# A four-layer graph network on one core: a new order of TensorE's work in the first layer, and products stored with the summed index innermost

## The chip, the core and the metric

The kernel runs on one core of one Trainium2 chip. Its time is the device time of one execution in microseconds. The core has a matrix engine (TensorE, PE in the profile, with its weight loads as PEld), three engines for elementwise work (VectorE or DVE, ScalarE or ACT, GpSimd or POOL) and a queue that issues transfers (SyncE or SP). Each engine works through its own instructions in order; between engines, order is kept by semaphores.

## The reference

There are 3,125 nodes with 16 features and 103,125 directed edges, sorted by destination. Four layers follow one another, each on `h = relu(layernorm(x))`, each added to `x`. Cut to what matters here:

```
layer 0 (3 rounds):                       # "first layer", rounds 0, 1, 2
    e_in = concat(X[dst], X[src])
    msgs = mlp3(e_in)                     # 32 -> 9 -> 9 -> 9, relu between
    m    = segment_sum(msgs, dst)
    X    = mlp3(concat(X, m))             # 25 -> 9 -> 9 -> 16
layer 1:  w = (edge_attr_4 @ enet_w.T + enet_b) as [e, i, o]
          msg[e, o] = sum_i v[src][e, i] * w[e, i, o];  mean over dst, + v @ root, batch norm
layer 2:  the same kind of product with edge_attr_8 (8 attributes and a bias); sum over src
layer 3:  outer products of node features with sums of neighbours
```

## The kernel before, in words

The edges are cut into 816 tiles of 128; eight tiles make a group, so every pass over the edges has `NG` = 102 groups, and two groups make a pair. A group's edges lie on the 128 partitions. The kernel has a short prologue, then six passes: rounds 0, 1 and 2 of layer 0 (`message_round`), and one pass each for layers 1, 2 and 3. Small dense steps lie between them.

`skewed(eng, stages)` writes each engine's order by hand. `stages` is a list of (lag, stage); at step s the engine runs, in the order of the list, each stage for group s minus its lag. All waits are semaphores between these stages; most buffers are double (group modulo 2).

In a round of layer 0, TensorE's order at step s is, in the kernel before:

1. `window_turns`, on even groups only: it loads a register with the window's first node (`start_of`, L321), then one small matmul (L769) turns 128 columns of a transposed table into `bank[0]`. ScalarE copies them to `win` (`window_copies`, L1160).
2. `z_of` for group s-2 (L899): the second matrix of the edge network, two fp32 passes. It needs `tT`, ScalarE's copy (L1105) of what `turns` wrote.
3. `window_scatters` for group s-4 (L758 a one-column lead where one-hots are loaded, L808 eight matmuls): the segment sum.
4. `rest_gathers` (L750, 16 matmuls of 128x126): the source side of the four last tiles of the group, by one-hot matmuls.
5. `window_gathers` (L733, four matmuls for each of `more[b]` further tiles; L790, 16 short matmuls for the destination side from `win`). All its waits stand ahead of its first matmul.
6. `turns` for group s-1 (L880): transposes `gs`, which VectorE made (L1476).

The source side of a group's eight tiles has three ways: `ND0[b]` tiles are fetched by GpSimd's indirect transfers (L604, one per tile, from a table in DRAM), `MORE[b]` by L733 and four by L750. `b` is the group's number modulo 2. VectorE reduces what L750 and L733 wrote (L1457, L1467), adds the fetched tiles and the destination side (L1476), makes the one-hots of the source side (L1434), adds window sums (L1565) and makes the low halves of the parts (L1521).

Round 0 alone also makes one-hots that the later rounds load from DRAM: VectorE makes `ohX` (L1443) and, as the last thing of its step, `ohm` for group s-3 (L1450). ScalarE, right behind the copy `tT` of a group (L1105), narrows that group's `ohX` to 8 bits (L1108), and VectorE's L1443 waits for the narrowed one of two groups earlier, since the buffer is shared:

```
wait_reuse(eng, s_xg, 0, g, 1)
wait_reuse(eng, s_x8, 0, g, 1)
eng.tensor_scalar(oh[0][b][:, 0, :], bc[0][b][:, :], part_f[:, 0:1], None, ...
```

In layers 1 and 2, TensorE makes `y` (L917) for each edge: `k` = 5 or 9 matrices of 16 outputs. ScalarE copies the last one (the bias, L1143) into `yw`; VectorE multiplies the others by the edge's attributes into `yw` (`message`, L1511, 256 products in one instruction, two of them for a group in layer 1 and four in layer 2), and then sums over k (L1514). In layer 1 VectorE's order is: one-hots (L1434), `message` for group s-2, then `select16` for group s-1 (L1457, twice), which releases TensorE's transpose of `gx` (L880), ScalarE's copy, and the next `y`.

## Time and profile before

| | |
|---|---|
| median of 3 runs | 3315.16 us (3314.28 to 3328.69) |
| the profiled execution | 3341.52 us, span 3339.4 us |
| mean granted TensorE clock | 0.89 of full |
| PE busy | 2675.7 us (80% of the span) |
| DVE busy | 2431.1 us (73%) |
| POOL busy | 1655.7 us (50%) |
| ACT busy | 895.7 us (27%) |

The shares are means over passes with different limits. By the times of the first and last instructions of each kind, round 0 takes 136 to 604 us of the span, round 1 661 to 1053, round 2 1105 to 1499, layer 1 1552 to 2152, layer 2 2194 to 2827 and layer 3 2856 to 3278. PE's two clock levels are 2.4 GHz (1.0) and 1.2 GHz (0.5).

### The profile page before, as it was taken

The page shows a single profiled execution, that of the slowest core. Times are in us where ns is not written, and L with a number is a line of the kernel's source. Part 1 is how long each engine was busy: PE and PEld are TensorE (multiplying, and loading weights), DVE is VectorE, ACT ScalarE, POOL GpSimd, SP SyncE. Part 2 cuts the span into 40 slices and gives each one's busy share as a digit, 9 for nine tenths or more (in the row PEclk, how much of TensorE's full clock was granted, in tenths as well). Part 3 has the DMA queues.
Part 4 walks back from the last instruction along what each step waited for, and adds up shares of the span by engine and source line. Part 5 has one row for each costly group of instructions (what it writes and reads, how often), then busy time and mean ns, then how long its engine had stood idle before and what let it go on. Part 6 is the DMA issues. An engine that isn't in the chain of part 4 may idle for free. (4 is left out here: it accounts for less than half of the span.)

```text
span 3339.4 us, 91383 instructions
## 1 busy us (share of the span) xinstructions
PE 2675.7 (80%) x26869; PEld 2064.4 (62%) x26870; DVE 2431.1 (73%) x6623; ACT 895.7 (27%) x2869; POOL 1655.7 (50%) x2047
## 2 busy tenths in 40 slices
PE   0488888688887788885777777679999999799997
PEld 0466777577776677774555555456666666566666
DVE  3688888455554555555666666679999998899995
ACT  0266566322222222221111111122222222111111
POOL 2366666276764567764766676435555555000000
PEclk9878777687998779997888889789999999899997
DMA  6355555344543445541222222100000000011110
GB/s 74 80 153 153 152 154 155 74 112 107 121 118 78 92 106 120 120 113 35 50 49 50 49 50 49 34 18 20 22 20 20 22 20 18 26 31 31 31 31 7
DMA packets 303123, 231.10 MB, mean 69 GB/s; under 512 B 107212, under 2 KB 289996, under 8 KB 303052
## 3 DMA queue, kind: packets, MB, share of 16 engines
q1 hardware_dynamic: 251700, 222.59, 23.3%
q0 software_dynamic: 38560, 7.06, 4.9%
q10 hardware_dynamic: 12792, 0.55, 0.4%
q8 instruction: 39, 0.64, 0.1%
q14 instruction: 32, 0.26, 0.0%
HBM read 201.91 MB, written 28.11 MB: 69 GB/s over the span
## 5 line engine op out<-in xcount | busy, mean ns | idle before, releaser
L604 POOL DMA_INDIRECT g<-table_b,rows x765 | 773.8, 1012 | 209.6 <-issue 209.3
L857 PE MATMUL bank<-ohm,ohY 128*112 128x456 f16 x3264 | 670.8, 358 | 33.1 <-DVE ohY L1538 30.2
L857 PEld LDWEIGHTS bank<-ohm,ohY 128*112 128x112 f16 x3264 | 415.1, 130 | 244.2 <-DVE ohY L1538 32.4
L582 POOL TENSOR_TENSOR ohY<-parts,q7d 128x896 f16<-128x896 f16 x204 | 344.6, 1710 | 349.5 <-DVE parts L1528 349.5
L1550 DVE TENSOR_SCALAR ohm<-iota_m,m4s 128x456 f16<-128x456 f16 x1632 | 441.0, 422 | 21.2 <-PE bank L857 18.6
L604 POOL DMA_INDIRECT gx<-table_h,rows x408 | 391.6, 960 | 116.4 <-issue 115.8
L750 PE MATMUL bank<-tabB,ohY 128*128 128x126 f16 x4896 | 428.5, 249 | 5.7 <-DVE ohY L1434 3.6
L917 PE MATMUL bank<-bd_y,tT 128*128 128x288 f32 (+1 forms) x1224 | 400.5, 467 | 4.0 <-ACT tT L1093 3.8
L1511 DVE TENSOR_TENSOR yw<-bank,ea 128x256 f32<-128x256 f32 x612 | 244.8, 423 | 217.8 <-ACT yw L1143 203.7
L750 PEld LDWEIGHTS bank<-tabB,ohY 128*128 128x128 f16 x4896 | 365.4, 109 | 44.9 <-issue 21.5
L1514 DVE TENSOR_REDUCE msg<-yw 128x128 f32<-128x640 f32 (+1 forms) x204 | 342.8, 1681 | 7.0
L1457 DVE TENSOR_REDUCE g<-bank 128x36 f32<-128x504 f32 x306 | 206.8, 676 | 152.1 <-PE bank L750 151.0
L790 PE MATMUL bank<-win,ohX 128*128 128x9 f16 (+1 forms) x8160 | 284.9, 169 | 0.0
L917 PEld LDWEIGHTS bank<-bd_y,tT 128*128 128x128 f32 x1224 | 231.0, 202 | 77.0 <-issue 12.5
L790 PEld LDWEIGHTS bank<-win,ohX 128*128 128x128 fp8e4 (+1 forms) x8160 | 258.9, 97 | 3.1
L1105 ACT ACTIVATE tT<-bank,sc 72x128 f32<-72x128 f32 x306 | 111.1, 363 | 548.1 <-PE bank L880 526.4
L1538 DVE TENSOR_TENSOR ohY<-parts,q7d 128x896 f16<-128x896 f16 x204 | 231.0, 1263 | 0.0
L598 POOL TENSOR_TENSOR rows<-work,ones_i 128x8 int32<-128x8 int32 x204 | 44.6, 219 | 357.3 <-DMA table_b<-AB 136.5
L899 PE MATMUL bank<-bd_e,tT 73*128 73x72 f32 x612 | 147.4, 326 | 91.8 <-ACT tT L1105 85.1
L1151 ACT ACTIVATE parts<-msg,sc 128x128 f16<-128x128 f32 x204 | 83.7, 410 | 484.8 <-DVE msg L1514 484.8
L1143 ACT ACTIVATE yw<-bank 128x32 f32<-128x32 f32 (+1 forms) x612 | 126.4, 207 | 307.1 <-PE bank L917 307.1
L750 PEld LDWEIGHTS bank<-tabH,ohY 128*128 128x128 f16 x1632 | 174.6, 108 | 55.2 <-issue 40.2
(249 smaller groups left out, 3685.6 us busy)
## 6 DMA issues: line engine op xcount, KB each, us to landing
ohX<-onehots_x SPq DMA_DIRECT2D x408, 128.0 KB
ohX<-onehots_m SPq DMA_DIRECT2D x306, 128.0 KB
bcX<-rel_dst SPq DMA_DIRECT2D x102, 256.0 KB
bcY<-lo_src SPq DMA_DIRECT2D x103, 171.0 KB
bcY<-lo_src SPq DMA_DIRECT2D x103, 142.5 KB
onehots_x<-ohX SPq DMA_DIRECT2D x102, 128.0 KB
onehots_m<-ohX SPq DMA_DIRECT2D x102, 128.0 KB
g<-table_b,rows POOLq DMA_INDIRECT x765
```

Source lines behind the costliest of these rows:

```text
L582: ins = eng.tensor_tensor(spread7[b][:, :, p, :, :], parts[b][:, :, p * F:(p + 1) * F].unsqueeze(2).broadcast_to([128, GT, Q7, F]), q7s[:, ...
L604: eng.indirect_dma_start(dst[b][:, t, :], None, tab[:, :], bass.IndirectOffsetOnAxis(at[:, b, t:t + 1], 0)) \
L750: mm = eng.matmul(bank[k][:, t * HI * f:(t + 1) * HI * f], oh[1][b][:, c, at * 128:(at + 1) * 128], view[:, p, c, :, :], start=(c == 0 and ...
L790: mm = eng.matmul(bank[b][:, t * f:(t + 1) * f], from_x[:, t * 128:(t + 1) * 128], win[pair[1]][:, p * f:(p + 1) * f], start=p == 0, stop= ...
L857: mm = eng.matmul(acc[p][0:Q7 * F, 0:SPAN7], spread7[b][:, t, p, :, :].rearrange("p q f -> p (q f)"), ohm[b][:, t, 0:SPAN7], start=first a ...
L899: eng.matmul(ybank[b][:, 0:k], tT[b][0:k + 1, :], bd_e[0:k + 1, :, :].rearrange("p t o -> p (t o)"), start=True, stop=True).then_inc(s_z, 1)
L917: eng.matmul(to[c % len(to)][:, 0:per * k * F], tT[b][:, :], w[:, c * per:(c + 1) * per, :].rearrange("p t o -> p (t o)"), start=True, sto ...
L1457: return eng.tensor_reduce(dst, view, AX.X, ALU.max)
L1511: eng.tensor_tensor(yw[:, c * per:(c + 1) * per, 0:k - 1, :], y[:, :, 0:k - 1, :], e.broadcast_to([128, per, k - 1, F]), ALU.mult).then_in ...
L1514: eng.tensor_reduce(msg[b][:, :, :], yw[:, :, 0:k, :].rearrange("p t k o -> p t o k"), AX.X, ALU.add).then_inc(s_msg, 1)
L1538: ins = eng.tensor_tensor(spread7[b][:, :, p, :, :], parts[b][:, :, p * F:(p + 1) * F].unsqueeze(2).broadcast_to([128, GT, Q7, F]), q7s[:, ...
L1550: ins = eng.tensor_scalar(ohm[b][:, t, 0:span], iota_m[:, 0:span], m[:, bass.ds(g * GT + t, 1)], None, ALU.is_equal)
```

## The change

It has two parts. In the first layer, TensorE's order at step s becomes: scatter of group s-4, z of group s-2, rest gather of group s, register load and window turn of group s (even groups), window gather, turn of group s-1. The window turn now writes columns of `ybank[1]`, the wait for the table stands in the rest gather, and the window gather waits for `gs` on both kinds of groups. ScalarE's list is put in the same order. `ND0` goes from (3, 2) to (2, 2), so four tiles of a pair are fetched and not five, and `MORE` from (1, 2) to (2, 2). In layers 1 and 2, `yw` is stored as [tile, output, k] and not as [tile, k, output]: the reduce over k reads consecutive floats, and the product reads its PSUM operand, and the bias copy writes, with a stride.

```
-    ND0 = (3, 2)
+    ND0 = (2, 2)
...
+    WIN_AT = 128
...
-        yw = sb("yw", [128, GT, K2, F])
+        yw_flat = sb("yw", [128, GT * F * K2])
+        yw = {k: yw_flat[:, 0:GT * F * k].rearrange("p (t o k) -> p t o k", o=F, k=k) for k in (K1, K2)}
...
+                    if table_done is not None and isinstance(g, int) and g == 0:
+                        eng.wait_ge(s_td, table_done * 4)
...
+            def window_turns9(base):
+                def window_group(g, b, pair):
+                    if b:
+                        return
+                    start = start_of(eng, pair)
+                    wait_reuse(eng, s_hi, base, g, 1, 3)
+                    eng.matmul(ybank[1][:, WIN_AT:WIN_AT + 2 * HID], tab_w[0:2 * HID, bass.ds(start, WIN)],
+                               ident16b[0:2 * HID, 0:2 * HID], start=True, stop=True).then_inc(s_wt, 2)
+                return window_group
...
                     eng.wait_ge(s_wc, xbase + g + (2 - b))
+                    if f == HID or b:
+                        gather_read(eng, free, fbase, g, per, turned)
...
-                        skewed(eng, [(0, window_turns(r + 1, s_in, base, 1, 2 * HID)), (2, middle[1]),
-                                     (4, window_scatters(base, P9, 2 * HID + 1, lbase)),
-                                     (0, rest_gathers(base, tabB, 4, lambda b: (2 + b,), MORE)),
+                        skewed(eng, [(4, window_scatters(base, P9, 2 * HID + 1, lbase)), (2, middle[1]),
+                                     (0, rest_gathers(base, tabB, 4, lambda b: (2 + b,), MORE, r + 1)),
+                                     (0, window_turns9(base)),
                                      (0, window_gathers(base, HID, s_in, base, 1, lbase, False, MORE)),
                                      (1, middle[0])])
...
-                        eng.activation(yw[:, c * per:(c + 1) * per, k - 1, :], y[:, :, k - 1, :],
+                        eng.activation(yw[k][:, c * per:(c + 1) * per, :, k - 1], y[:, :, k - 1, :],
...
-                        skewed(eng, [(0, window_copies(base, 2 * HID)), (2, z_parts(base, used_by(s_sc, base))),
-                                     (1, turn)] + [(4, narrow_m)] * first)
+                        skewed(eng, [(2, z_parts(base, used_by(s_sc, base))),
+                                     (0, window_copies(base, 2 * HID, ybank[1], WIN_AT)), (1, turn)] +
+                               [(4, narrow_m)] * first)
...
-                        eng.tensor_tensor(yw[:, c * per:(c + 1) * per, 0:k - 1, :], y[:, :, 0:k - 1, :],
-                                          e.broadcast_to([128, per, k - 1, F]), ALU.mult).then_inc(s_yr, 1)
+                        eng.tensor_tensor(yw[k][:, c * per:(c + 1) * per, :, 0:k - 1], y[:, :, :, 0:k - 1],
+                                          e.broadcast_to([128, per, F, k - 1]), ALU.mult).then_inc(s_yr, 1)
...
-                    eng.tensor_reduce(msg[b][:, :, :], yw[:, :, 0:k, :].rearrange("p t k o -> p t o k"), AX.X,
-                                      ALU.add).then_inc(s_msg, 1)
+                    eng.tensor_reduce(msg[b][:, :, :], yw[k], AX.X, ALU.add).then_inc(s_msg, 1)
```

## Rows read from the trace of the kernel before

**Rows 1.** Windows: round 0, round 1, layer 1, layer 2 (columns in the first line).

```profile
core 0: us, PE busy (x) PEld busy (x) DVE busy (x) ACT busy (x) POOL busy (x), PEclk, DMA share, GB/s
140.00:600.00 460.00, 379.73 (x4889) 324.74 (x4888) 380.90 (x1524) 277.44 (x639) 303.47 (x397) 0.79 0.55 153
665.00:1050.00 385.00, 330.06 (x4961) 285.76 (x4958) 219.04 (x640) 98.33 (x344) 268.07 (x396) 0.91 0.48 114
1560.00:2145.00 585.00, 421.95 (x2954) 306.63 (x2954) 400.71 (x837) 112.00 (x395) 409.81 (x543) 0.90 0.24 50
2200.00:2820.00 620.00, 595.76 (x4194) 418.50 (x4193) 588.25 (x1386) 174.04 (x743) 333.48 (x199) 1.00 0.07 21
```

**Rows 2.** Windows of line L1476 alone, one per group: busy (count), PEclk.

```profile
140.00:600.00 460.00, 22.98 (x99) 0.79 0.55 153
665.00:1050.00 385.00, 23.05 (x99) 0.91 0.48 114
840.00:931.00 91.00, 5.82 (x25) 1.00 0.53 123
```

**Rows 3.** Windows of line L1514 alone, one per group: layer 1.

```profile
1560.00:2145.00 585.00, 121.87 (x99) 0.90 0.24 50
```

**Rows 4.** Timeline of round 2, full clock: start, duration, instruction, [idle before <-releaser].

```profile
1442.75 0.28 PE L880 MATMUL bank<-ident,gs 128*72 128x128 f32 x1
...
1443.96 0.61 PE L808 MATMUL bank<-ohX,parts 128*19 128x128 fp8e4 x8
...
1444.50 1.19 PE L750 MATMUL bank<-tabB,ohY 128*128 128x126 f16 x16
...
1445.53 0.67 PE L733 MATMUL bank<-tabB,ohY 128*128 128x126 f16 x8
...
1446.44 0.28 PE L880 MATMUL bank<-ident,gs 128*72 128x128 f32 x1
...
1447.04 0.18 PE L769 MATMUL bank<-ident16b,work 18*128 18x18 f16 x1 [0.32 <-issue]
...
1447.25 0.44 PE L899 MATMUL bank<-bd_e,tT 73*128 73x72 f32 x2
...
1454.60 0.18 PE L769 MATMUL bank<-ident16b,work 18*128 18x18 f16 x1 [0.76 <-issue]
```

**Rows 5.** Timeline, start of layer 3: a window turn with its gather right behind it.

```profile
2854.45 0.20 PE L769 MATMUL bank<-ident16b,work 32*128 32x32 f16 x1 [1.16 <-ACT work L1174]
...
2854.99 0.16 PE L758 MATMUL bank<-ident16b 128*1 128x1 f16 x1 [0.34 <-ACT win L1160]
```

**Rows 6.** Timeline of round 0, full clock: from one scatter of an even step to the next.

```profile
351.84 0.61 PE L808 MATMUL bank<-ohm,parts 128*19 128x128 f16 x8 [0.88 <-DVE ohm L1450]
...
354.11 0.28 PE L880 MATMUL bank<-ident,gs 128*72 128x128 f32 x1
...
354.69 1.04 ACT L1108 ACTIVATE ohX<-ohX 128x1024 fp8e4<-128x1024 f16 x1
...
355.94 0.48 DVE L1443 TENSOR_SCALAR ohX<-bcX,part_f 128x1024 f16<-128x1024 f16 x1
...
360.07 0.61 PE L808 MATMUL bank<-ohm,parts 128*19 128x128 f16 x8 [0.42 <-DVE ohm L1450]
```

**Rows 7.** Timeline of layer 1: TensorE's wait for VectorE's select.

```profile
1706.39 0.32 PE L880 MATMUL bank<-ident,gx 128*128 128x128 f32 x1 [1.88 <-DVE gx L1457]
```

**Rows 8.** Timeline, start of round 1: VectorE's wait for the first fetched tiles.

```profile
660.81 0.23 DVE L1476 TENSOR_TENSOR gs<-bank,g 128x72 f32<-128x72 f32 x1 [7.16 <-DMA g<-table_b,rows]
```

**Rows 9.** Groups by form: count | busy us, mean ns of one | idle before, releaser.

```profile
L604 POOL DMA_INDIRECT gx<-table_h,rows x408 | 391.6, 960 | 116.4 <-issue 115.8 <-PE bank L880 0.6
...
L1511 DVE TENSOR_TENSOR yw<-bank,ea 128x256 f32<-128x256 f32 x612 | 244.8, 423 | 217.8 <-ACT yw L1143 203.7
...
L1514 DVE TENSOR_REDUCE msg<-yw 128x128 f32<-128x640 f32 x102 | 126.6, 1241 | 3.5
...
L1457 DVE TENSOR_REDUCE gx<-bank 128x32 f32<-128x448 f32 x204 | 116.8, 613 | 2.2 <-PE bank L750 2.2
...
L1389 DVE TENSOR_REDUCE amax<-bd_y 128x1 f32<-128x640 f32 x1 | 0.8, 820 | 0.2 <-issue 0.2
```

More of the change, by code:

```diff
@@ L181, in gnn_program @@
         zr = [sb(f"zr{b}", [128, GT, HID]) for b in range(2)]
-        yw = sb("yw", [128, GT, K2, F])
-        iota_i = yw[:, :, :, :].rearrange("p t k o -> p (t k o)")[:, 0:SPAN4].bitcast(i32)
+        yw_flat = sb("yw", [128, GT * F * K2])
+        yw = {k: yw_flat[:, 0:GT * F * k].rearrange("p (t o k) -> p t o k", o=F, k=k) for k in (K1, K2)}
+        iota_i = yw_flat[:, 0:SPAN4].bitcast(i32)
         msg = [sb(f"msg{b}", [128, GT, F]) for b in range(2)]
@@ L735, in b_tile, with rest_gathers @@
                 return mm
-            def rest_gathers(base, tab, per_bank, banks_of, more=(0, 0)):
+            def rest_gathers(base, tab, per_bank, banks_of, more=(0, 0), table_done=None):
                 f = tab.shape[3]
@@ L779, in gather_group @@
                         eng.wait_ge(s_lx[slot_of(b, pair)], loads_by(lbase, g, slot_of(b, pair)))
-                    if b:
-                        gather_read(eng, free, fbase, g, per, turned)
                     for k in range(more[b]):
@@ L1152, in hi_parts, with window_copies @@
                 return hi_group
-            def window_copies(xbase, two_f):
+            def window_copies(xbase, two_f, src=bank[0], at=0):
                 def copy_group(g, b, pair):
@@ L1159, in copy_group @@
                     wait_reuse(eng, s_xg, xbase, g, 1, 3)
-                    eng.activation(win[pair[1]][:, 0:two_f], bank[0][:, 0:two_f], ACT.Copy).then_inc(s_wc, 2)
+                    eng.activation(win[pair[1]][:, 0:two_f], src[:, at:at + two_f], ACT.Copy).then_inc(s_wc, 2)
                 return copy_group
@@ L1508, in message_group @@
                         eng.wait_ge(s_yb, g * n + (c + ybase + 1))
-                        y = banks[c % len(banks)][:, 0:per * k * F].rearrange("p (t k o) -> p t k o", k=k, o=F)
-                        e = ea[:, bass.ds(g * GT + c * per, per), :].unsqueeze(3)
-                        eng.tensor_tensor(yw[:, c * per:(c + 1) * per, 0:k - 1, :], y[:, :, 0:k - 1, :],
-                                          e.broadcast_to([128, per, k - 1, F]), ALU.mult).then_inc(s_yr, 1)
+                        y = banks[c % len(banks)][:, 0:per * k * F].rearrange("p (t k o) -> p t o k", k=k, o=F)
+                        e = ea[:, bass.ds(g * GT + c * per, per), :].unsqueeze(2)
+                        eng.tensor_tensor(yw[k][:, c * per:(c + 1) * per, :, 0:k - 1], y[:, :, :, 0:k - 1],
+                                          e.broadcast_to([128, per, F, k - 1]), ALU.mult).then_inc(s_yr, 1)
                     eng.wait_ge(s_yr, g * n + (n + ybase))
-                    eng.tensor_reduce(msg[b][:, :, :], yw[:, :, 0:k, :].rearrange("p t k o -> p t o k"), AX.X,
-                                      ALU.add).then_inc(s_msg, 1)
+                    eng.tensor_reduce(msg[b][:, :, :], yw[k], AX.X, ALU.add).then_inc(s_msg, 1)
                 return message_group
```

## The prediction

> **What bounds the kernel now.** I read the windows by pass first: they show that the passes have different limits. Layer 2 keeps PE 96% busy at full clock, round 0 keeps PE and VectorE both at 83%, rounds 1 and 2 PE at 86%, and layer 1 none above 72% [rows 1]. Counting one line per group gives the period of a group: 460/99 = 4.65 us in round 0, 385/99 = 3.89 in round 1 (round 2 is alike), 3.64 in a stretch of round 1 at full clock [rows 2], and 5.91 in layer 1 [rows 3]. A pair is two of these. The chain of waits only names layer 3 and the end, which the change leaves alone; so for each pass I looked in the timeline for what waits last.
>
> In rounds 1 and 2 it is PE's own order. From one turn to the next, PE waits for ScalarE's copy before z, and on even groups for the register load: the window turn starts 0.60 us after the turn before it, 0.32 of it idle, and in every other pair, where the loop branches, 0.76 is idle [rows 4]. In round 0 at full clock it is a ring over three engines: `ohm` of VectorE, scatter, rest gather, gather and turn on PE, copy and narrowing on ScalarE, and VectorE's L1443, which waits for the narrowed buffer. The scatter does wait for VectorE (0.88 and 0.42 us), from it to the turn are 2.27 us, the narrowing ends at 355.73 and L1443 starts at 355.94; the next even scatter is at 360.07, so a pair takes 8.23 us [rows 6]. In layer 1 it is a ring as well: PE stands still 1.88 us for VectorE's select [rows 7], which stands in VectorE's queue behind products and reduce.
>
> **Layer 1, reduce.** The reduce of 640 floats read at a pitch of 64 bytes takes 1241 ns; one of the same size read consecutively takes 820 [rows 9]. That is 0.42 us less per group, and it lies on the ring: 0.42 x 102 = 43 us. The next to be late would be GpSimd's fetches: busy 409.81/99 = 4.14 us a group [rows 1] and four gaps of 116.4/408 = 0.285 [rows 9], 5.28 in all. The new period, 5.91 - 0.42 = 5.49, stays above it, so I take the whole 43.
>
> **Layer 1, product.** It now reads PSUM at a pitch and writes runs of four floats; the trace has no such product. Lower bound nothing: a reduce of 448 floats read from PSUM at that pitch takes 613 ns [rows 9], about what 820 x 448/640 = 574 and some fixed cost give, so PSUM shows no penalty. Upper bound the reduce's own penalty, (1241 - 820)/640 = 0.66 ns a float: 0.17 us for each of two products, and layer 1 gains 8 us. I take nothing, since the PSUM reduce is the nearest row. For the bias copy, a few floats at a pitch on ScalarE, I take nothing too. The Trainium skill speaks against this edit: by "Advanced Engine Details and Errata", PSUM Cachelines, every two consecutive elements should be contiguous for best throughput. By that rule the product pays and the sum would be near the upper bound; the PSUM reduce here disagrees.
>
> **Layer 2.** The same edit shortens VectorE's reduce of 1152 floats by about 0.66 x 1152 = 0.76 us a group and could lengthen four products by 0.68. PE is 96% busy at full clock [rows 1]; it sets the pace, and what VectorE saves is idle time. Zero, by both bounds, and also where the products pay. Layer 3 is untouched.
>
> **Rounds 1 and 2.** New order, at full clock, from row to row [rows 4]. The scatter fills the wait for ScalarE's copy: turn 0.27, lead and scatter 0.54, and z starts 0.82 after the turn instead of standing idle there. Then z about 0.40 (0.44 with its tail), rest gather 1445.53 - 1444.50 = 1.03, eight matmuls and the gather 1446.44 - 1445.53 = 0.91. Odd step: 3.16 us. On even steps the register load can run while the rest gather's 1.03 us execute. Before, with little queued ahead of it, it left 0.32 or 0.76 idle; I leave 0.05 of it. But the window turn now stands directly ahead of the gather that needs its copy: one such pair of rows has 0.54 from turn to next matmul, 0.34 idle for ScalarE [rows 5]. Even step: 3.75. With 0.10 for the branch, 7.01 a pair against 2 x 3.64 = 7.28: 0.27 less. The four more matmuls of `MORE` (16 take 1.03, so 0.26) are in this. GpSimd issues four fetches and not five, 1.25 us less a pair, and VectorE reduces 126 floats more, 0.13 by the rate of the PSUM reduce; neither binds. At half clock the matmuls that were added cost twice, and the load was less exposed; I take no gain there. With PEclk 0.91, 82% is full clock: 0.27 x 0.82 x 102 pairs = 23 us less. Bounds: the turn with its register waits at 0.80 (nothing gained) and PE at full clock throughout (7.78 to 7.01 a pair, 78 us).
>
> **Round starts.** VectorE waits 7.16 us for the first fetches [rows 8]; one of three goes, 1.25 us [rows 9], in three rounds: 4 us less. The later rest gather is hidden there.
>
> **Round 0.** The same reorder lengthens the ring on even steps. Behind the scatter that waits for `ohm` now stand z (0.40), the window turn with its copy (0.54 and 0.05) and four more matmuls (0.26) before the turn that lets ScalarE narrow: 1.25 us more, of which about 0.10 was slack. So 1.15 more a pair at full clock. At half clock (PEclk 0.79 is 42% of the time) a pair takes 10.76, by 9.29 = 0.58 x 8.23 + 0.42 x 10.76. The ring alone, with its 2.27 us on PE lengthened by about half, since its gaps don't grow, would take 9.4, so PE's own order set the pace there with 1.0 to 1.4 of slack. The additions are some 1.7 at that clock: I take 0.7 more. Together (0.58 x 1.15 + 0.42 x 0.7) x 51 = 49 us more. The old order hid z and the window turn ahead of that scatter; with that cover gone they cost this. Odd steps add only z, and I leave them at nothing. Bounds: 10 (the ring gives way somewhere) and 80.
>
> **Sum.** -43 - 23 - 4 + 49 = -21 us. Made against the profiled execution: 3341.5 to about 3320. That execution is 26 us above the median of the runs; the same difference on the median gives 3294 us.
>
> **Rivals.** The bound between change and no change is 0.5%, 17 us, about what a measurement of this kernel can tell.
>
> *Slower:* the ring of round 0 costs more than the rest brings. If the window turn takes 0.80 (its register waits stand behind the wait for the copy), the ring adds 1.4 at full clock and 1.0 at half, 63 us, the idler PE keeps the half clock longer (8 points of 2.5 us a pair, 10 us), and rounds 1 and 2 gain nothing: 73 - 43 - 4 = +26, 3341 us. It decides from a round 0 of +64 us. For it: the scatter's wait for VectorE in the rows. Against: most of round 0 is a mixture of both clocks.
>
> *Much faster:* rounds 1 and 2 stay at full clock. PE's idle gaps get shorter, and the fully busy layer 2 runs at 1.00 while layer 1 has 0.90 [rows 1]. -78 and the other terms: -76, 3239 us. Against: round 0 with 83% has 0.79. The Trainium skill has in "TensorE: Matmul & The Clock Gate", What's actually happening, that the throttled clock is the default and activity releases it; by that, rounds 1 and 2 would gain and round 0 lose.
>
> *Round 0 nearly unchanged* (+10): -60, 3255 us.
>
> *The products pay the pitch:* layer 1 gains 8 and not 43: +14, 3329 us.
>
> *The edit of layer 1 does not do what it says,* because fetches that land late take over at once: layer 1 gains 15, sum +7, 3322 us.
>
> **Chances.** Forecast 0.34 (its own range 3275 to 3315), slower 0.25, much faster 0.21, round 0 unchanged 0.08, products 0.08, late fetches 0.04. Faster by over 0.5%: two thirds of the forecast's share, and the two fast rivals, less a little for their errors: 0.47. Slower: most of the slow rival and part of the products: 0.26. Within: 0.27. The range 3236 to 3352 takes in both large rivals.
>
> **What would show it.** In the profile after: L1514 at 640 floats near 820 ns and L1511 still near 423; layer 1's period at 5.5 us and PE's wait for the select still there; layer 2 at 6.26 with more idle VectorE; in rounds 1 and 2 no idle time before z and 0.3 us of it, for ScalarE's copy, before the first matmul of even gathers; in round 0 a wait of over 1 us of L1443 for L1108 on every second group and a period near 5.1. The prediction is wrong if the products slow down, if round 0 keeps its 4.65, or if the clock of rounds 1 and 2 changes.

## The result, and the profile after

The changed kernel takes 3265.28 us (median of 4 runs, 3261.50 to 3272.67); the kernel before, run beside it, 3317.61 (4 runs, 3314.28 to 3328.69). The ratio is 0.984, interval 0.981 to 0.987: 52 us less, where the forecast had 21. The profiled execution of the changed kernel took 3261.50 us, its span 3259.8.

Where the time went, by pass. A time here is that from the start of the first to the start of the last instruction of a line that runs once per group (VectorE's L1492 and L1530, once L1476 and L1514), so it holds 101 periods of a group; in brackets the period. The clock is the mean granted one. Both columns are one profiled execution each.

| pass | before, us | clock | after, us | clock | difference | forecast |
|---|---|---|---|---|---|---|
| round 0 | 468.1 (4.63) | 0.79 | 533.9 (5.29) | 0.69 | +65.8 | +49 |
| round 1 | 391.9 (3.88) | 0.91 | 352.1 (3.49) | 0.99 | -39.8 | rounds 1 and 2 |
| round 2 | 393.3 (3.89) | 0.90 | 352.8 (3.49) | 0.99 | -40.5 | together -23 |
| layer 1 | 599.4 (5.94) | 0.90 | 548.1 (5.43) | 0.96 | -51.3 | -43 |
| layer 2 | 632.5 (6.26) | 0.99 | 629.8 (6.24) | 0.99 | -2.7 | 0 |
| layer 3 | 421.6 | 0.99 | 421.5 | 0.99 | -0.1 | 0 |

The passes sum to -68.6; the spans differ by 79.6, so about 11 went in the stretches between the passes and around them.

The row of the page that gives the granted clock in 40 slices, in tenths, changed kernel:

```profile
PEclk7676666659999699997999999799999999999997
```

The first nine slices are round 0 and what lies around it, at 5 to 7 tenths; from there on it is 9 but for single slices. The windows by pass of the changed kernel (columns as in [rows 1]; round 0, round 1, round 2, layer 1, layer 2):

```profile
138.00:664.00 526.00, 428.14 (x5099) 373.39 (x5099) 388.18 (x1524) 284.40 (x640) 249.29 (x347) 0.69 0.47 136
728.00:1072.00 344.00, 313.13 (x5162) 275.82 (x5160) 225.19 (x637) 97.97 (x343) 222.65 (x345) 0.99 0.49 131
1130.00:1476.00 346.00, 314.42 (x5170) 276.79 (x5170) 225.90 (x639) 98.54 (x345) 223.59 (x347) 0.99 0.49 130
1536.00:2072.00 536.00, 386.67 (x2954) 287.88 (x2953) 358.37 (x835) 124.42 (x395) 415.21 (x542) 0.96 0.25 54
2123.00:2744.00 621.00, 597.69 (x4210) 420.64 (x4209) 515.30 (x1390) 196.10 (x745) 336.24 (x200) 1.00 0.07 21
```

Against [rows 1]: in layer 2 VectorE is 73 us less busy in a stretch as long, and the pass is no shorter: PE is 96% busy as before. In round 0 PE's busy time grew by 48 us for 99 groups. The added matmuls are 13 us of it at full clock (0.26 a pair); most of the rest is matmuls at the lower clock (a scatter of eight takes 0.61 us at full clock and 1.02 at half, below); VectorE, with hardly more to do, is busy 74% and not 83%. Both wait more for each other.

Round 1 at full clock, timeline of PE (columns as in [rows 4]):

```profile
1057.73 0.28 PE L895 MATMUL bank<-ident,gs 128*72 128x128 f32 x1
...
1057.97 0.61 PE L823 MATMUL bank<-ohX,parts 128*19 128x128 fp8e4 x8
1058.54 0.44 PE L914 MATMUL bank<-bd_e,tT 73*128 73x72 f32 x2
1058.82 1.18 PE L754 MATMUL bank<-tabB,ohY 128*128 128x126 f16 x16
1059.84 0.67 PE L735 MATMUL bank<-tabB,ohY 128*128 128x126 f16 x8
...
1060.75 0.28 PE L895 MATMUL bank<-ident,gs 128*72 128x128 f32 x1
...
1061.99 1.18 PE L754 MATMUL bank<-tabB,ohY 128*128 128x126 f16 x16
1063.11 0.18 PE L784 MATMUL bank<-ident16b,work 18*128 18x18 f16 x1
1063.84 0.68 PE L735 MATMUL bank<-tabB,ohY 128*128 128x126 f16 x8 [0.55 <-ACT win L1175]
...
1064.76 0.28 PE L895 MATMUL bank<-ident,gs 128*72 128x128 f32 x1
```

Read it from turn (L895) to turn. The odd step takes 1060.75 - 1057.73 = 3.02 us, nothing in it is idle; before z stands the scatter, and z starts 0.81 after the turn. The even step takes 4.01; z starts 0.96 after the turn. The rest gather starts at 1061.99 and the window turn (L784) at 1063.11, 1.12 later, where the first rest gather is followed by its neighbour after 1.02: of the register load of [rows 4] 0.10 is left. But from the window turn to the gather behind it are 0.73 us, of which 0.55 are idle for ScalarE's copy of the window. A pair is 7.03 here, 6.98 on the mean.

Round 0, timeline of PE, ScalarE and VectorE. First from one scatter of an even step at full clock (346.25), then at half clock (356.19):

```profile
346.25 0.61 PE L823 MATMUL bank<-ohm,parts 128*19 128x128 f16 x8 [0.97 <-DVE ohm L1466]
...
346.79 0.44 PE L914 MATMUL bank<-bd_e,tT 73*128 73x72 f32 x2
...
347.25 1.19 PE L754 MATMUL bank<-tabB,ohY 128*128 128x126 f16 x16
...
348.53 0.18 PE L784 MATMUL bank<-ident16b,work 18*128 18x18 f16 x1
...
349.12 0.68 PE L735 MATMUL bank<-tabB,ohY 128*128 128x126 f16 x8 [0.41 <-ACT win L1175]
...
350.04 0.28 PE L895 MATMUL bank<-ident,gs 128*72 128x128 f32 x1
...
350.71 1.04 ACT L1123 ACTIVATE ohX<-ohX 128x1024 fp8e4<-128x1024 f16 x1
...
351.89 0.49 DVE L1459 TENSOR_SCALAR ohX<-bcX,part_f 128x1024 f16<-128x1024 f16 x1 [0.77 <-ACT ohX L1123]
...
356.19 1.02 PE L823 MATMUL bank<-ohm,parts 128*19 128x128 f16 x8 [2.21 <-DVE ohm L1466]
...
361.26 0.41 PE L895 MATMUL bank<-ident,gs 128*72 128x128 f32 x1
...
361.97 1.04 ACT L1123 ACTIVATE ohX<-ohX 128x1024 fp8e4<-128x1024 f16 x1
...
363.15 0.49 DVE L1459 TENSOR_SCALAR ohX<-bcX,part_f 128x1024 f16<-128x1024 f16 x1 [2.69 <-ACT ohX L1123]
```

This is the ring of the prediction with its new members. From the scatter to the turn it takes 3.79 us at full clock, where [rows 6] had 2.27; at half clock 5.07. In that stretch L1459 stands 2.69 us for the narrowing, and just ahead of it PE had stood 2.21 us for `ohm`. Over the round PE's waits for `ohm` are 75.1 us in 53 waits (22.0 in 43 before), those of L1459 for the narrowing 90.3 in 51 (30.4 in 46): about once in every pair, at either clock.

The groups by form of the changed kernel (columns as in [rows 9]):

```profile
L1527 DVE TENSOR_TENSOR yw<-bank,ea 128x256 f32<-128x256 f32 x612 | 244.6, 421 | 210.1 <-ACT yw L1158 192.4
...
L1530 DVE TENSOR_REDUCE msg<-yw 128x128 f32<-128x1152 f32 x102 | 138.0, 1353 | 3.5
...
L1158 ACT ACTIVATE yw<-bank 128x32 f32<-128x32 f32 x408 | 93.1, 228 | 123.4 <-PE bank L932 123.4
...
L1530 DVE TENSOR_REDUCE msg<-yw 128x128 f32<-128x640 f32 x102 | 83.7, 820 | 3.5
...
L895 PE MATMUL bank<-ident,gx 128*128 128x128 f32 x204 | 61.2, 300 | 160.9 <-DMA gx<-table_h,rows 85.7 <-DVE gx L1473 74.7 <-ACT gx L1182 0.4
...
L1158 ACT ACTIVATE yw<-bank 128x64 f32<-128x64 f32 x204 | 58.5, 287 | 141.8 <-PE bank L932 141.8
```

The reduce of 640 floats takes 820 ns, to the nanosecond what the consecutive reduce of the kernel before took [rows 9], and the product 421 against 423: the pitch moved from SBUF, where it cost 0.66 ns a float, to PSUM, where VectorE does not pay for it. The last row but one shows something new: PE's turn in layer 1 now waits 85.7 us in sum for fetched rows that land late and 74.7 for the select. The same row of the kernel before:

```profile
L880 PE MATMUL bank<-ident,gx 128*128 128x128 f32 x204 | 61.4, 301 | 176.2 <-DVE gx L1457 167.7 <-DMA gx<-table_h,rows 8.1 <-ACT gx L1167 0.4
```

### The profile page after: what moved, and what is told of

Same layout as the page of the kernel before. It is cut to its first block and busy times, and to the rows that moved or that the text cites. A ratio compares the mean times of both kernels' runs of the same rounds, so it can differ in the third digit from the quotient of the medians.

```text
span 3259.8 us, 92547 instructions
## 1 busy us (share of the span) xinstructions
PE 2651.0 (81%) x27481; PEld 2071.5 (64%) x27482; DVE 2333.2 (72%) x6623; ACT 937.5 (29%) x2869; POOL 1514.8 (46%) x1894
## 5 line engine op out<-in xcount | busy, mean ns | idle before, releaser
L606 POOL DMA_INDIRECT g<-table_b,rows x612 | 627.6, 1025 | 167.6 <-issue 165.7
L1565 DVE TENSOR_SCALAR ohm<-iota_m,m4s 128x456 f16<-128x456 f16 x1632 | 423.8, 338 | 95.0 <-PE bank L872 95.0
L754 PE MATMUL bank<-tabB,ohY 128*128 128x126 f16 x4896 | 417.8, 245 | 4.4 <-ACT work L1189 3.4
L754 PEld LDWEIGHTS bank<-tabB,ohY 128*128 128x128 f16 x4896 | 381.5, 110 | 7.6 <-issue 6.0
L932 PE MATMUL bank<-bd_y,tT 128*128 128x288 f32 (+1 forms) x1224 | 377.9, 447 | 3.2 <-ACT tT L1108 3.2
L735 PE MATMUL bank<-tabB,ohY 128*128 128x126 f16 x2448 | 232.2, 244 | 75.2 <-ACT win L1175 72.4
L932 PEld LDWEIGHTS bank<-bd_y,tT 128*128 128x128 f32 x1224 | 222.8, 195 | 70.5 <-ACT tT L1108 4.1
L735 PEld LDWEIGHTS bank<-tabB,ohY 128*128 128x128 f16 x2448 | 180.5, 106 | 90.9 <-issue 68.8
L1158 ACT ACTIVATE yw<-bank 128x32 f32<-128x32 f32 (+1 forms) x612 | 151.6, 248 | 265.2 <-PE bank L932 265.2
L1530 DVE TENSOR_REDUCE msg<-yw 128x128 f32<-128x640 f32 (+1 forms) x204 | 221.7, 1087 | 7.0
L1553 DVE TENSOR_TENSOR ohY<-parts,q7d 128x896 f16<-128x896 f16 x204 | 213.8, 1094 | 0.0
L1483 DVE TENSOR_REDUCE g<-bank 128x18 f32<-128x252 f32 x306 | 125.7, 411 | 109.0 <-PE bank L805 108.6
```

The costliest lines, as they stand in the source:

```text
L606: eng.indirect_dma_start(dst[b][:, t, :], None, tab[:, :], bass.IndirectOffsetOnAxis(at[:, b, t:t + 1], 0)) \
L735: mm = eng.matmul(bank_cols, oh[1][b][:, c, at * 128:(at + 1) * 128], view[:, p, c, :, :], start=(c == 0 and p == 0), stop=(c == 1 and p = ...
L754: mm = eng.matmul(bank[k][:, t * HI * f:(t + 1) * HI * f], oh[1][b][:, c, at * 128:(at + 1) * 128], view[:, p, c, :, :], start=(c == 0 and ...
L932: eng.matmul(to[c % len(to)][:, 0:per * k * F], tT[b][:, :], w[:, c * per:(c + 1) * per, :].rearrange("p t o -> p (t o)"), start=True, sto ...
L1530: eng.tensor_reduce(msg[b][:, :, :], yw[k], AX.X, ALU.add).then_inc(s_msg, 1)
L1553: ins = eng.tensor_tensor(spread7[b][:, :, p, :, :], parts[b][:, :, p * F:(p + 1) * F].unsqueeze(2).broadcast_to([128, GT, Q7, F]), q7s[:, ...
```

## The experiments

The kernel before was run beside each group of four: 3331.89 us (median of 13 runs) beside the first four below, 3322.41 (13) beside the next four, 3317.22 (13) beside the last four. The times by pass come from one profiled execution of each run, which can lie off its run's median by as much as the effect looked for; where it matters, both are given.

**The kernel before, once more.** No edit: is the clock of 0.79, 0.91, 0.90 by pass the kernel's, or that one execution's?

> The kernel before, profiled once more, to see whether the clock of rounds 1 and 2 is a matter of the kernel or of the one execution. Theory A (the share of time that PE is busy sets the clock): PEclk in rounds 1 and 2 is again about 0.91 and a group takes 3.8 to 3.95 us on average. Theory B (the profiled execution of before drew a slow stretch): PEclk is 0.97 or more and a group takes 3.65 to 3.70 us.

Measured 3348.85 us (one run), and by pass 465.5 (clock 0.79), 399.7 (0.89), 393.9 (0.90), 599.0 (0.90), 632.3. The pattern is the kernel's. How much rounds 1 and 2 vary is seen with two experiments below that leave them as they were (layout alone, layer 1 filled): together they took 785, 794, 769 and 772 us, at 0.91 and 0.90, 0.89 and 0.90, 0.92 and 0.96, 0.93 and 0.93. The same instructions take the shorter time where the clock is higher. A gain of 80 there is thus 64 to 89, by the execution of before that it is held against.

**The layout alone.** The kernel before with the three edits of `yw`:

```diff
-        yw = sb("yw", [128, GT, K2, F])
+        yw_flat = sb("yw", [128, GT * F * K2])
+        yw = {k: yw_flat[:, 0:GT * F * k].rearrange("p (t o k) -> p t o k", o=F, k=k) for k in (K1, K2)}
...
-                    eng.tensor_reduce(msg[b][:, :, :], yw[:, :, 0:k, :].rearrange("p t k o -> p t o k"), AX.X,
-                                      ALU.add).then_inc(s_msg, 1)
+                    eng.tensor_reduce(msg[b][:, :, :], yw[k], AX.X, ALU.add).then_inc(s_msg, 1)
```

> Only yw stored as [tile, output, k] in layers 1 and 2; the first layer as before. If this part alone makes what layers 1 and 2 show after the full change (599.4 to 548.1 us and 632.5 to 629.8): layer 1 at 5.4 us a group, layer 2 unchanged at 6.25 with VectorE waiting about 0.7 us a group more, total 50 to 56 us less, 0.983 to 0.985. If the 8 us beyond the predicted 43 come from a clock that the first layer carries over, layer 1 gains 43: 0.987.

Measured 3262.23 us (4 runs, 3251.68 to 3276.37), ratio 0.978, interval 0.971 to 0.985. Round 0 467.9, rounds 389.4 and 379.7, layer 1 551.8 (5.46), layer 2 629.5. Its window of layer 1:

```profile
1540.00:2092.00 552.00, 403.63 (x3012) 298.23 (x3009) 366.18 (x854) 127.28 (x404) 424.76 (x550) 0.94 0.24 53
```

Layer 1's gain is the layout's (48 us here, 51 in the changed kernel), and the ratio of the layout alone is as good as that of the whole change. By pass, all that the change does in the first three rounds is -15 us against the profiled kernel before, and +2 against this run.

**The tiles alone.** The kernel before with one line changed:

```diff
-    ND0 = (3, 2)
+    ND0 = (2, 2)
```

> Only ND0 = (2, 2): four fetched tiles a pair, four matmuls more on PE, the order as before. At an unchanged clock PE's 0.26 us a pair lengthen rounds 1 and 2 to about 3.77 a group at full clock (13 us each more) and round 0 by about 10: 30 us more in all, 1.009. Theory A with a threshold that this little crosses: PEclk rises to 0.95 or more and rounds 1 and 2 stay at 385 to 392 us, total 1.000 to 1.003. If fetching was the bound in the first layer: it gets faster, 0.99.

Measured 3399.01 us (4 runs, 3389.25 to 3406.18), ratio 1.020, interval 1.012 to 1.027. Round 0 478.8 (clock 0.85), rounds 413.0 (0.89) and 422.4 (0.86). With the old order four more matmuls a pair cost 50 us in rounds 1 and 2 (42 to 66, by the execution of before), half a microsecond a pair. That is not their price at full clock: pairs that run wholly at full clock take 7.51 us for 7.40, and more pairs run at half clock (split by the clock at the end of this section). So the clock fell with the added work here, where the prediction's 0.26 supposes an unchanged one; in round 0 the same edit raised it, and the round took 11 us more. The fetch that they save had not been waited for: in round 1 of the kernel before, VectorE's waits for fetched tiles are 4.9 us in sum.

**The order alone.** The changed kernel with ND0 at (3, 2) and the old `yw`:

> Only the new order on PE and ScalarE, with five fetched tiles a pair and yw as before. Round 0: z (0.4 us) and the window turn with its copy (0.6) in the ring, 1.0 a pair at full clock, 40 to 55 us more. Rounds 1 and 2: PE would need 6.7 us a pair, GpSimd's five fetches at 1.28 and its small instructions about 7.0, so about 3.5 a group if the clock stays up (theory A), 357 us each, total 1.002 to 0.993; with the clock at 0.91 as before, 3.7 a group and total 1.004 to 1.008.

Measured 3358.96 us (10 runs, 3345.59 to 3364.61), ratio 1.009, interval 1.005 to 1.012. Round 0 509.9 (0.78), rounds 376.8 and 377.0 (3.73). Windows of round 1 and 2:

```profile
703.00:1080.00 377.00, 315.84 (x5045) 273.64 (x5045) 217.88 (x653) 100.37 (x351) 275.19 (x401) 0.97 0.51 117
1133.00:1510.00 377.00, 320.72 (x5044) 278.13 (x5044) 218.16 (x653) 100.36 (x351) 274.92 (x401) 0.95 0.50 117
```

and the waits of round 1 (us in total, times, longest):

```profile
DVE gs L1491 <- DMA g<-table_b,rows: 91.2, 56, 6.5
```

In the changed kernel's round 1 the same wait comes 3 times, 2.9 us in sum. So the new order with five fetches runs into late fetches: its pairs take 7.47 us at full clock and 7.47 in the rest. The tiles are what takes that wait away again: alone each is a loss (order: rounds -31, round 0 +42; tiles: rounds +50), together they make -80 of rounds 1 and 2. (This profiled execution was the fastest of the ten, 13 us under their median.) Neither part's price can be read from the other kernel.

**Round 0 in the old order.** The changed kernel, but round 0 has PE's and ScalarE's old lists:

```diff
+                        if lbase is None:
+                            skewed(eng, [(0, window_turns(r + 1, s_in, base, 1, 2 * HID)), (2, middle[1]),
+                                         (4, window_scatters(base, P9, 2 * HID + 1, lbase)),
+                                         (0, rest_gathers(base, tabB, 4, lambda b: (2 + b,), MORE)),
+                                         (0, window_gathers(base, HID, s_in, base, 1, lbase, False, MORE)),
+                                         (1, middle[0])])
+                        else:
...
+                        if first:
+                            skewed(eng, [(0, window_copies(base, 2 * HID)), (2, z_parts(base, used_by(s_sc, base))),
+                                         (1, turn), (4, narrow_m)])
+                        else:
```

> The changed kernel, but in round 0 PE and ScalarE keep the order of the kernel before (window turn at the head of the step, z ahead of the scatter); rounds 1 and 2 keep the new order, the tiles stay at (2, 2) and the new layout stays. Theory A (round 0's loss comes from z and the window turn standing between the scatter that waits for VectorE and the turn that lets ScalarE narrow): round 0 returns from 534 to about 475-485 us, as in the run with the tiles alone (479), no wait of VectorE's converting L1459 for ScalarE above 40 us in sum, rounds 1 and 2 stay at 352 each, total about 55 us under the changed kernel: ratio to before 0.965. Theory B (round 0's loss is the lower clock by itself, which the four tiles bring): round 0 stays above 515, ratio 0.98. Theory C (the clock of rounds 1 and 2 hangs on what round 0 did before): they move away from 352 by more than 5.

Measured 3212.97 us (4 runs, 3211.09 to 3218.99), ratio 0.966, interval 0.960 to 0.971. Round 0 479.7, rounds 359.1 (0.96) and 352.0 (0.99). Theory A: the order of round 0 alone is worth 54 us. Round 1 lies 7 us above its 352, by more than the 5 that theory C asks for, at a lower clock; round 2 does not. One execution can't tell whether that is chance.

**The window turn one step early.** The changed kernel with the window turn and its copy at lag 0 and all else one step later, in rounds 0 to 2:

```diff
-                        skewed(eng, [(4, window_scatters(base, P9, 2 * HID + 1, lbase)), (2, middle[1]),
-                                     (0, rest_gathers(base, tabB, 4, lambda b: (2 + b,), MORE, r + 1)),
-                                     (0, window_turns9(base)),
-                                     (0, window_gathers(base, HID, s_in, base, 1, lbase, False, MORE)),
-                                     (1, middle[0])])
+                        skewed(eng, [(5, window_scatters(base, P9, 2 * HID + 1, lbase)), (3, middle[1]),
+                                     (1, rest_gathers(base, tabB, 4, lambda b: (2 + b,), MORE)),
+                                     (0, window_turns9(base, r + 1)),
+                                     (1, window_gathers(base, HID, s_in, base, 1, lbase, False, MORE)),
+                                     (2, middle[0])])
```

> The changed kernel, with the window turn on PE and its copy on ScalarE one step ahead of everything else in rounds 0 to 2 (all other lags are one more). The gather then never waits for the copy of a window turned directly ahead of it. Theory A: the 0.55 us wait on even gathers goes in rounds 1 and 2 (51 of them in each, so up to 28 us a round: 352 falls to 325-335), and round 0's ring sheds the window turn's copy: 534 falls to 500-520, since z and the four matmuls stay in the ring. Total 60 to 75 us under the changed kernel, ratio 0.96. Theory B (in rounds 1 and 2 another limit is right behind: four fetches of GpSimd a group, or ScalarE): under 10 us a round. Theory C (round 0's ring is set by z alone): round 0 stays at 530.

Measured 3178.21 us (4 runs, 3176.07 to 3184.23), ratio 0.955, interval 0.950 to 0.960. Round 0 499.8, rounds 328.5 and 327.5 (3.25). In the timeline of its round 1 the gather follows the window turn at once:

```profile
803.54 1.19 PE L754 MATMUL bank<-tabB,ohY 128*128 128x126 f16 x16
804.65 0.18 PE L786 MATMUL bank<-ident16b,work 18*128 18x18 f16 x1
804.77 0.68 PE L735 MATMUL bank<-tabB,ohY 128*128 128x126 f16 x8
```

Here 0.12 us from turn to gather instead of 0.73: that would be 0.61 x 50.5 = 31 a round, and 24 and 25 were gained. PE no longer waits for the copy, but late fetches are back as a small limit, in round 1 (us in total, times, longest; 2.9 in 3 times before this edit):

```profile
DVE gs L1494 <- DMA g<-table_b,rows: 17.9, 12, 5.1
```

**Both.** Round 0 in the old order, rounds 1 and 2 with the early window turn (both edits above):

> The two before this one together: round 0 wholly in the order of the kernel before, rounds 1 and 2 in the new order with the window turn one step early. If the two effects are independent, round 0 is 475-485 and rounds 1 and 2 325-335 each: total about 3165 to 3185 with a before of 3317, ratio 0.955 to 0.96. If rounds 1 and 2 have another limit right behind, 0.965 as with round 0's order alone.

Measured 3159.49 us (4 runs, 3157.34 to 3163.21), ratio 0.950, interval 0.945 to 0.955. Round 0 480.5, rounds 327.5 and 329.1, layer 1 547.6. The effects are independent, and this is the fastest version: 106 us under the changed kernel by the medians, 102 by the three rounds.

**The kernel before, filled.** Does PE's idle time hold the clock at 0.91? The kernel before with matmuls ahead of z whose result nothing reads (added work, in rounds 0 to 2):

```diff
+                def fill_group(g, b, pair):
+                    eng.wait_ge(s_hi, base + g)
+                    for _ in range(5):
+                        eng.matmul(ybank[1 - b][:, 128:256], ident16b[:, :], ident16b[:, :], start=True, stop=True)
...
-                        skewed(eng, [(0, window_turns(r + 1, s_in, base, 1, 2 * HID)), (2, middle[1]),
+                        skewed(eng, [(2, fill(base)),
+                                     (0, window_turns(r + 1, s_in, base, 1, 2 * HID)), (2, middle[1]),
```

> The kernel before, with five more matmuls of 128 x 128 fp16 in every step of rounds 0 to 2, ahead of z, where PE stands idle for ScalarE's copy or for the register load; nothing reads their result. Five times 128 columns are about 0.27 us a step at full clock. Theory A (PE's idle time in rounds 1 and 2 is what holds the clock at 0.91; whoever fills it gets the clock back, whatever the order): the clock of rounds 1 and 2 rises to 0.96 or more, and they take no longer in spite of the added work, 370 to 392 each. Theory B (the clock follows something else, such as the order or the gap for GpSimd's fetches): the clock stays near 0.91 and the rounds take 5 to 27 us more each. Layer 1 and layer 2 stay as before.

Measured 3298.35 us (10 runs, 3289.92 to 3309.33), ratio 0.9934, interval 0.9905 to 0.9963: with 1530 matmuls more the kernel is faster. Windows of round 0, 1 and 2:

```profile
140.00:590.00 450.00, 374.72 (x5427) 319.70 (x5425) 378.70 (x1538) 281.17 (x645) 305.29 (x397) 0.92 0.58 157
646.00:1022.00 376.00, 343.72 (x5541) 302.14 (x5542) 220.30 (x652) 100.11 (x351) 271.94 (x401) 0.99 0.49 117
1075.00:1455.00 380.00, 346.47 (x5538) 303.46 (x5538) 219.43 (x650) 100.11 (x351) 272.71 (x401) 0.98 0.48 116
```

The clock of round 0 goes from 0.79 to 0.92, those of rounds 1 and 2 to 0.99 and 0.98. Round 0 takes 453.6 (-14.5), rounds 1 and 2 together 756 (-29). These 43 us are against the profiled execution of before, 24 above its median; the medians here differ by 24. The order is the old one, so the clock can come from filled gaps alone. And at this clock the old order still takes 51 us more than the changed kernel's 705: so much the clock does not explain.

**Both, with round 0 filled.** The same matmuls in round 0 of the fastest version:

> Round 0 in the order of the kernel before and the window turn one step early in rounds 1 and 2 (the run with both), and in round 0 alone five more matmuls of 128 x 128 fp16 a step ahead of z, whose result nothing reads. Theory A (idle PE time costs the clock, and filling it gives the clock back): round 0's clock rises from 0.84 to 0.90 or more and the round falls from 480 to 450-460, all else stays: total 20 to 28 us under the run with both (3159). Theory B (the filling helped only in the kernel with five fetches): the round stays at 480 or grows by up to 27.

Measured 3163.75 us (4 runs, 3157.34 to 3170.54), ratio 0.953, interval 0.950 to 0.956: nothing gained over the run with both. Its window of round 0:

```profile
135.00:614.00 479.00, 411.21 (x5640) 359.40 (x5638) 390.11 (x1532) 282.24 (x646) 258.10 (x351) 0.84 0.52 150
```

PE is busy 33 us more than in the run with both (378.02 in a window as long) and the clock is 0.84 against 0.85. The time is theory B's, its reason is not, since the next run, with four fetches a pair as well, did gain by filling. A filled gap does not give the clock back everywhere.

**The changed kernel, round 0 filled.** Ten of these matmuls on every even step, ahead of the scatter that waits for VectorE:

```diff
+                    if b:
+                        return
+                    wait_reuse(eng, s_ac, base, g, 1, 3)
+                    for _ in range(10):
+                        eng.matmul(acc[pair[1]][:, 256:384], ident16b[:, :], ident16b[:, :], start=True, stop=True)
...
-                        skewed(eng, [(4, window_scatters(base, P9, 2 * HID + 1, lbase)), (2, middle[1]),
+                        skewed(eng, ([(4, fill_acc(base))] if lbase is None else []) +
+                                    [(4, window_scatters(base, P9, 2 * HID + 1, lbase)), (2, middle[1]),
```

> The changed kernel, with ten more matmuls of 128 x 128 fp16 in round 0 on every even step, ahead of the scatter that waits for VectorE (they write a free part of the accumulator's bank before it is started, and nothing reads them). It takes the loss of round 0 (534 against 468) apart. Theory A (a longer ring at a lower clock, the clock being lower because the longer ring leaves PE idle): the clock rises from 0.69 to 0.80 or more and the round falls to 495-515; what is left above 468 is the ring alone. Theory B (the ring alone): the clock may rise but the round stays at 530 or above, since what is off PE sets the pace. Rounds 1 and 2 stay at 352.

Measured 3245.72 us (4 runs, 3242.04 to 3247.62), ratio 0.978, interval 0.975 to 0.980. Its window of round 0:

```profile
134.00:646.00 512.00, 426.26 (x5644) 368.39 (x5644) 393.37 (x1544) 288.81 (x648) 253.68 (x352) 0.82 0.48 141
```

Clock 0.82 instead of 0.69, and 511.7 us instead of 533.9. So with four fetches too the clock comes back when PE's gap is filled, and about 22 of the 66 us that round 0 lost go with the lower clock. It is no exact share: 0.82 is also above the 0.79 of before, and the added matmuls take time of their own. The nearest comparison for the ring is round 0 in the old order with the same tiles, 479.7 at 0.84: 32 us less at about the same clock.

**The kernel before, layer 1 filled.** Sixteen on every even step of layer 1, ahead of the turn that waits for the select (same `fill_acc`, lag 3):

> The kernel before, with sixteen more matmuls of 128 x 128 fp16 on every even step of layer 1, ahead of the turn that waits for VectorE's select; nothing reads them. Layer 1 gave 51 us where the shorter reduce alone makes 43. Theory A (the other 8 are the clock, 0.90 to 0.96): here the clock of layer 1 rises to 0.95 or more and the layer falls from 599 to 589-595, with the reduce as long as before. Theory B (the 8 come from somewhere else in the change): the layer stays at 597 to 601, or grows where the matmuls are not hidden (0.85 us at full clock on half the groups, 43 us at most).

Measured 3306.93 us (10 runs, 3289.51 to 3319.75), ratio 0.9965, interval 0.9943 to 0.9988. Layer 1 takes 578.1 us, 21 less than before. Its window of layer 1:

```profile
1538.00:2116.00 578.00, 446.82 (x3815) 347.40 (x3814) 407.94 (x854) 114.70 (x404) 414.37 (x549) 0.94 0.23 51
```

and the group of its reduce:

```profile
L1525 DVE TENSOR_REDUCE msg<-yw 128x128 f32<-128x640 f32 x102 | 126.9, 1244 | 3.5
```

The reduce is as long as ever (1244 ns) and the layer gained more than the 4 to 10 us expected, at a clock of 0.94 where 0.95 was expected. The 21 us are between two executions. The medians differ by 10, and by the interval the whole kernel gained 4 to 19, so 21 is likely too much.

**Both, with both fillings.** Round 0's and layer 1's on the fastest version:

> The run with both and the filling in round 0, and the filling of layer 1 on top. If both fillings pay by the clock alone, layer 1 falls by another 3 to 8 us (its clock is at 0.95 already) and the total lies at about 3128 to 3133, the fastest of all; if the filled time in layer 1 was no longer idle, layer 1 grows and the total is above the run with the filling of round 0 alone.

Measured 3160.69 us (4 runs, 3158.08 to 3163.97), ratio 0.952, interval 0.950 to 0.955. Layer 1 550.4 at clock 0.97, against 547.6 at 0.95: no gain. With the short reduce, layer 1 is at 5.42 us a group; the prediction's reckoning of GpSimd's fetches (5.28) and the new wait for rows that land late make the fetches the likely next limit. No run took them away, so this is argued, not shown.

**The same traces, split by the clock.** A pair is the time from VectorE's L1476 (its line in each kernel) of an even group to that of the next even group; rounds 1 and 2 have 50 each. A pair counts as full if the granted clock was 1.0 throughout.

| rounds 1 and 2 | full pairs | mean, us | other pairs | mean, us |
|---|---|---|---|---|
| before | 61 | 7.40 | 39 | 8.37 |
| tiles alone | 40 | 7.51 | 60 | 8.79 |
| order alone | 84 | 7.47 | 16 | 7.47 |
| before, filled | 93 | 7.48 | 7 | 7.53 |
| changed | 96 | 6.97 | 4 | 7.33 |
| window turn early | 96 | 6.47 | 4 | 7.10 |

Full pair against full pair, order and tiles together gain 0.43 us, 43 us in both rounds; the other 37 of the 80 are time at half clock that vanished. The filled kernel says the same: 29 for the clock, 51 for the rest, of which 8 are its added matmuls (7.48 for 7.40). In layer 1, by L1514 in the same way, full pairs take 11.09 us before (only 6 of 50), 11.13 with the layer filled (30), 10.51 with the layout alone (27) and 10.57 in the changed kernel (31).

## Why the prediction came out as it did

The direction was right and the size was not. The step that failed is the term of rounds 1 and 2: -23 us forecast, -80 measured. It carried the clock over from the kernel before ("With PEclk 0.91, 82% is full clock") and took nothing at half clock ("I take no gain there"); the runs showed a clock of 0.99, worth about 37 us. It also read the old pair at full clock too short (7.28 for 7.40), so that the gain there was 0.43 and not 0.27. The prediction itself names a changed clock of rounds 1 and 2 as a sign that it is wrong.

- **Rounds 1 and 2, order.** The new pair is right: forecast 7.01 us at full clock, measured 6.97. Two errors cancel in it. The odd step was 3.02 for 3.16, mostly because z takes 0.28 and not 0.40; the even one 4.01 for 3.75, mostly because window turn and copy take 0.73 and not 0.54. The register load is hidden to 0.10, for 0.05. The old pair is wrong: 91/25 = 3.64 us a group [rows 2] divides by the count, but between 25 instructions lie 24 periods, and they are 3.69 each, 7.39 a pair:

```profile
841.27 0.23 DVE L1476 TENSOR_TENSOR gs<-bank,g 128x72 f32<-128x72 f32 x1 [0.18 <-DVE g L1467]
...
929.94 0.23 DVE L1476 TENSOR_TENSOR gs<-bank,g 128x72 f32<-128x72 f32 x1 [0.18 <-DVE g L1467]
```

  With 7.40 and all else as it was, the term would have been (7.40 - 7.01) x 0.82 x 102 = 33 us. That mends 10 of the 57 us; the rest goes with the clock.
- **Rounds 1 and 2, clock.** Wrong. The clock went to 0.99, and the rounds gave 80 us and not 23: 43 at full clock, 37 as half-clock time that vanished. It was the *much faster* rival's mechanism and its price (-78), at a chance of 0.21. The filled kernel shows that PE's gaps alone can hold the clock down: old order, gaps filled, 0.99 and 0.98. More work is not enough, though: the tiles alone gave PE more to do and its clock fell to 0.89 and 0.86. The evidence was in the rows: layer 2 without gaps at 1.00. What I held against it, round 0 with PE 83% busy at 0.79, was no counter-example: matmuls at half clock are busy longer, so a busy share mixes how much there is to do with the clock that it is done at. The clock gate as the Trainium skill tells it ("TensorE: Matmul & The Clock Gate", What's actually happening: throttled by default, released by activity) agrees with these rounds (0.91 to 0.99), with the loss of round 0 (0.79 to 0.69), and with the filled kernels but one (0.84 for 0.85); the tiles alone (0.90 to 0.86 in round 2) it does not explain by itself.
- **Round 0.** The right ring, the right side, 66 us for 49. The experiments take it apart, each from one profiled execution: tiles 468 to 479 (+11); z, register load and window turn behind the scatter, 480 to 500 (+20); the gather's wait for the copy of a window turned directly ahead of it, 500 to 534 (+34). The last step also takes the one-step shift of everything else back, so it is not the wait alone. The prediction's weights were 0.26, 0.40 and 0.59 of 1.25. In the timeline at full clock the ring grew by 3.79 - 2.27 = 1.52: z 0.46, window turn to gather 0.59, the four matmuls 0.22, and 0.25 for the register load (1.28 from rest gather to window turn, for 1.03), where 0.05 was allowed. The prediction left the clock at 0.79, and it fell to 0.69; filling gave 22 us back. It also gave PE's own order 1.0 to 1.4 us of slack at half clock, and PE's wait for `ohm` in nearly every pair, 43 times already before, does not bear that out. This was close to the *slower* rival's round 0 (+73), without its other half.
- **Layer 1.** The term of 43 us is the reduce by its duration, and the duration is right: 1241 - 820 = 421 ns. That all of it comes off the period is not: full pairs gained 0.5 to 0.6 us, 26 to 31 us in the layer. The layer gave 51 because more of it ran at full clock (31 full pairs of 50, for 6). So the 43 are near by luck, with two errors against each other. What took the missing 0.1 us or more a group stays open: late fetches (85.7 us of waits for 8.1) and the longer bias copies are the candidates. The *late fetches* rival had 15 us for the layer and is wrong in its size at least.
- **Product and layer 2.** Right: 421 ns for 423, and layer 2 -2.7 us. The rule that I weighed, from the Trainium skill, "Advanced Engine Details and Errata", PSUM Cachelines (every two consecutive elements contiguous), does not show in VectorE's read here: 421 ns at the pitch, 423 without. ScalarE's strided bias copies, costed at nothing, take 228 and 287 ns for 198 and 224 before: 0.13 us a group in layer 1. Whether that lies on the ring no run shows.
- **Starts.** Forecast -4, about -11 with all that lies between the passes. VectorE's first wait in round 1 is now split in two, of which this is the part for the fetch (before, [rows 8] had 7.16):

```profile
723.43 0.23 DVE L1492 TENSOR_TENSOR gs<-bank,g 128x72 f32<-128x72 f32 x1 [4.23 <-DMA g<-table_b,rows]
```

- **Sum.** 49 - 23 - 43 - 4 = -21 became 66 - 80 - 51 - 3 - 11 = -79 between the two profiled executions. That of before was 24 us above its median and that of after 4 below its own, so the medians differ by 52. Two terms with opposite errors, +17 and -57, hide each other in part, and the scatter of the executions hides another 28 us: the medians are off the forecast by 31, the two profiled executions by 58. That the total is not further off is luck.

What stays open: why the filling moved the clock in round 0 of the kernel before (0.79 to 0.92) and of the changed one (0.69 to 0.82), and not in that of the fastest version (0.84). The three differ in what PE waits for, and where. Open too: why four more matmuls a pair, in the old order, lowered the clock of rounds 1 and 2 (0.91 and 0.90 to 0.89 and 0.86) and raised that of round 0 (0.79 to 0.85).

## What to carry to other kernels

Cost a change of PE's order at both clocks, and ask of each pass what it does to PE's gaps: a pass's clock is a result of the order and can't be carried over from the kernel before. The same order gained 80 us where PE sets the pace and lost 66 where a ring over three engines does, so choose it by pass. And a small product whose copy is awaited belongs a whole step ahead of its reader, not directly ahead: that alone gave 83 us here over the three rounds. And when you count instructions in a window, divide by the periods between them: one too many in 25 hid 12 of the 43 us here.

## What the hardware showed that I had not expected

Work that nothing reads made the kernel faster: 1530 matmuls more, 0.7% less time, clock 0.92, 0.99, 0.98 for 0.79, 0.91, 0.90. In layer 1, 816 matmuls more gave 4 to 19 us by the interval. The kernel before varied by 1.4% between executions (3301.62 to 3348.75, 13 runs), with rounds 1 and 2 at clocks from 0.89 to 0.96 for the same instructions; another time its 13 runs lay within 0.6%, so how much it varies is itself not steady. A reduce of 640 floats from SBUF at a pitch of 64 bytes costs 1.5 times the consecutive one, a product from PSUM at the same pitch nothing. The first agrees with the Trainium skill, "SBUF — State Buffer", Specifications (TRN2), which tells of a penalty for each access that crosses to a new line of 16 bytes.
